# Score products of layers 2 to 4 as pairs of row tiles in plain fp32

### What does this kernel compute?

```python
# L1: 128 queries, 256 keys
attn = jnp.einsum('bkhd,bnhd->bhkn', q, kmat) / DH          # 16 heads of 16
attn = jax.nn.softmax(masked(attn)); attn_out = jnp.einsum('bhkn,bnhd->bkhd', attn, v)
# then out projection + residual, rmsnorm, gelu MLP + residual
# L2
scores = jnp.einsum('bhqd,bhkd->bhqk', q, k) * scale        # 16 heads of 16
# softmax, values, projection, layer norm, gelu MLP
# L3: four query heads g share each key head k
scores = jnp.einsum('bkgld,bksd->bkgls', q, k) * scale      # d = 8
# softmax, values, projection, layer norm
```

### Which lines change?

L1's queries are spread over 2 slots of a head pair instead of 8, L2's keys over 4 instead of 8, and L3's keys over 4 instead of 8, and once instead of for a high and a low part. A product now contracts over the 32 rows (L1, L3) or 64 rows (L2) that hold its heads, and the two halves of a unit go to two different row tiles and banks, issued alternately. L3's products are plain fp32; the split of its keys and queries is gone, with VectorE's four operations for each batch element. The scores of a unit are issued together once both halves of the unit before have been read; half units that stood apart in TensorE's stream are joined at the later place.

```diff
             def scores(layer, b, u):
                 n = number(layer, b, u)
-                for half in halves:
-                    if n > N0:
-                        pe.wait_ge(scaled_halves, 2 * (n - 1 - N0) + half + 1)
-                    (scores1, scores2, scores3)[layer - 1](b, u, half).then_inc(scores_halves, 1)
+                if n > N0:
+                    pe.wait_ge(scaled_halves, 2 * (n - N0))
+                for mm in (scores1, scores2, scores3)[layer - 1](b, u):
+                    mm.then_inc(scores_halves, 1)
...
-            def scores1(b, u, half):
+            def quadrant(g):
+                return slice(g * ROW_TILE, (g + 1) * ROW_TILE)
+            def scores1(b, u):
...
-                for j in range(2):
-                    mm = pe.matmul(ps_s[:, 0, half, j * KEYS1:(j + 1) * KEYS1],
-                                   q_m[:, b, t, part * 4 + half * 2 + j, :], ks[:, b, t, :], start=True, stop=True)
+                for e in range(2):
+                    for half in range(2):
+                        own = quadrant(part * 2 + half)
+                        last[half] = pe.matmul(ps_s[:, 0, half, e * KEYS1:(e + 1) * KEYS1], q_m[own, b, t, e, :],
+                                               ks[own, b, t, :], start=True, stop=True)
...
-                return pe.matmul(ps_s[:, 0, half, :], qs[:, b, t, :],
-                                 k_m2[:, b, t, half * 4:half * 4 + 4, :].rearrange("p h i -> p (h i)"),
-                                 start=True, stop=True)
+                return [pe.matmul(ps_s[:, 0, half, :], qs[HALF[half], b, t, :],
+                                  k_m2[HALF[half], b, t].rearrange("p h i -> p (h i)"), start=True, stop=True)
+                        for half in range(2)]
...
-                for k, part in enumerate((k_hi_m, k_lo_m)):
-                    mm = pe.matmul(ps_s[:, 0, half, :], q_st[:, b, g, :], part[:, b, half * 512:(half + 1) * 512],
-                                   start=k == 0, stop=k == 1)
+                for half in range(2):
+                    own = quadrant(e * 2 + half)
+                    last[half] = pe.matmul(ps_s[:, 0, half, :], q_st[own, b, pair, :],
+                                           k_m3[own, b].rearrange("p h s -> p (h s)"), start=True, stop=True)
...
-            scores(1, 1, 1, (0,))
             values(1, 0, 3)
-            scores(1, 1, 1, (1,))
+            scores(1, 1, 1)
             x1(0)
-            scores(1, 1, 2, (0,))
             turn(1, 1, 0)
             out_product(1, 0)
             values(1, 1, 0)
-            scores(1, 1, 2, (1,))
+            scores(1, 1, 2)
...
             outer(2, 1, 0)
-            scores(3, 0, 1, (0,))
             outer(2, 1, 1)
-            scores(3, 0, 1, (1,))
+            scores(3, 0, 1)
...
-            scores(3, 0, 3, (0,))
             turn(3, 0, 1)
-            scores(3, 0, 3, (1,))
+            scores(3, 0, 3)
...
-            copy_q3(0)          # VectorE, likewise copy_q3(1): four subtractions of the high part
...
-                for g in range(GR3):                     # ScalarE's copy_q3
-                    own = HALF[g % 2]
-                    ins = nc.scalar.activation(q_st[own, b, g, :], ...)
-                ins.then_inc(q3_hi_ready[b], 1)
+                for pair in range(GR3 // 2):
+                    ins = nc.scalar.activation(q_st[:, b, pair, :], src[:, pair * TOK:(pair + 1) * TOK], ACT.Identity,
+                                               bias=col_of("bq", pair), scale=1.0)
+                copied(f"q3_{b}", ins)
...
-            def spread(dst, src):
+            def spread(dst, src, mask, n):
                 return nc.gpsimd.tensor_tensor(
-                    dst, src[:, None, :].broadcast_to([P, HT, TOK]),
-                    col[:, COLS["head_mask"]:COLS["head_mask"] + HT].unsqueeze(2).broadcast_to([P, HT, TOK]), ALU.mult)
+                    dst, src[:, None, :].broadcast_to([P, n, TOK]),
+                    col[:, COLS[mask]:COLS[mask] + n].unsqueeze(2).broadcast_to([P, n, TOK]), ALU.mult)
```

More of the change, by code:

```diff
@@ L40 @@
 KV3, DH3, GR3 = 8, 8, 4
+ROW_TILE = 32
+QUAD3 = ROW_TILE // DH3
 SCALE3 = float(DH3) ** -0.5
@@ L70 @@
                         ("ln1_w", 2), ("ln1_b", 2), ("q_b2", 2), ("k_b2", 2), ("ln2_w", 2), ("ln2_b", 2),
-                        ("fc_b", IC), ("bq", GR3), ("bk", 1), ("head_mask", HT), ("q1_mask", HT),
-                        ("kv_mask", KV3)])
+                        ("fc_b", IC), ("bq", GR3 // 2), ("bk", 1), ("head_mask", 2), ("half_mask", 4), ("q1_mask", 2),
+                        ("kv_mask", QUAD3)])
 ROWS, N_ROWS = offsets([("bo0", P), ("v_b1", 2 * FEAT), ("out_b", FEAT), ("mlp_b2", FEAT), ("v_b2", FEAT),
@@ L157, in xattn_stack @@
         carve = carver()
-        q_m = carve("q_m", [B, FC, HT, TOK])
+        q_m = carve("q_m", [B, FC, 2, TOK])
+        carve("unused", [B * FC * (HT - 2) * TOK])
         gelu_t = carve("gelu_t", [B, IC, TOK])
-        k_m2 = carve("k_m2", [B, FC, HT, TOK])
-        q_st = carve("q_st", [B, GR3, TOK], F32R)
+        k_m2 = carve("k_m2", [B, FC, 4, TOK])
+        q_st = carve("q_st", [B, GR3 // 2, TOK])
+        k_m3 = carve("k_m3", [B, QUAD3, TOK])
         m2_w = carve("m2_w", [2 * FC * INNER])
-        k_hi_m = carve("k_hi_m", [B, KV3 * TOK], F32R)
-        k_lo_m = carve("k_lo_m", [B, KV3 * TOK], F32R)
         v0 = sb("v0", [P, 2, B, CH * P])
@@ L213, in xattn_stack @@
         vpad3 = sb("vpad3", [P, B, KV3, 32])
-        k3_hi = sb("k3_hi", [P, B * TOK], F32R)
-        k3_lo = sb("k3_lo", [P, B * TOK])
+        ks3 = sb("ks3", [P, B * TOK])
         lat_t = sb("lat_t", [P, B, FC, TOK])
@@ L305, in xattn_stack @@
         k3_m_ready = per_batch("k3_m_ready")
-        q3_hi_ready = per_batch("q3_hi_ready")
         final_scaled = per_batch("final_scaled")
         final_ready = per_batch("final_ready")
-        k3_hi_ready = sem("k3_hi_ready")
         w_first_hi = sem("w_first_hi")
@@ L545, in _, with scores @@
             out0(PAIRS - 2, PAIRS, 0)
-            def scores(layer, b, u, halves=(0, 1)):
+            def scores(layer, b, u):
                 n = number(layer, b, u)
-                for half in halves:
-                    if n > N0:
-                        pe.wait_ge(scaled_halves, 2 * (n - 1 - N0) + half + 1)
-                    (scores1, scores2, scores3)[layer - 1](b, u, half).then_inc(scores_halves, 1)
+                if n > N0:
+                    pe.wait_ge(scaled_halves, 2 * (n - N0))
+                for mm in (scores1, scores2, scores3)[layer - 1](b, u):
+                    mm.then_inc(scores_halves, 1)
             def turn(layer, b, u, halves=(0, 1)):
@@ L605, in scores1 @@
                 copied(f"k1_{b}")
-                for j in range(2):
-                    mm = pe.matmul(ps_s[:, 0, half, j * KEYS1:(j + 1) * KEYS1],
-                                   q_m[:, b, t, part * 4 + half * 2 + j, :], ks[:, b, t, :], start=True, stop=True)
-                return mm
+                last = [None, None]
+                for e in range(2):
[3 more added lines that the diff above has]
+                                               ks[own, b, t, :], start=True, stop=True)
+                return last
             def values1(n, b, u):
@@ L695, in q2, with scores2 @@
                 project(f"q2_{b}", lambda c, t: a2_w[:, 0, c, t * P:(t + 1) * P], FC, lambda c: lat_t[:, b, c, :], TOK)
-            def scores2(b, t, half):
+            def scores2(b, t):
                 copied(f"q2_{b}")
                 pe.wait_ge(k_m2_ready[b], t + 1)
-                return pe.matmul(ps_s[:, 0, half, :], qs[:, b, t, :],
-                                 k_m2[:, b, t, half * 4:half * 4 + 4, :].rearrange("p h i -> p (h i)"),
-                                 start=True, stop=True)
+                return [pe.matmul(ps_s[:, 0, half, :], qs[HALF[half], b, t, :],
+                                  k_m2[HALF[half], b, t].rearrange("p h i -> p (h i)"), start=True, stop=True)
+                        for half in range(2)]
             def values2(n, b, t):
@@ L733, in q3, with scores3 @@
                 end(f"q3_{b}", mm)
-            def scores3(b, g, half):
+            def scores3(b, g):
                 copied(f"q3_{b}")
                 pe.wait_ge(k3_m_ready[b], 1)
-                for k, part in enumerate((k_hi_m, k_lo_m)):
-                    mm = pe.matmul(ps_s[:, 0, half, :], q_st[:, b, g, :], part[:, b, half * 512:(half + 1) * 512],
-                                   start=k == 0, stop=k == 1)
-                return mm
+                pair, e = divmod(g, 2)
+                last = [None, None]
+                for half in range(2):
+                    own = quadrant(e * 2 + half)
+                    last[half] = pe.matmul(ps_s[:, 0, half, :], q_st[own, b, pair, :],
+                                           k_m3[own, b].rearrange("p h s -> p (h s)"), start=True, stop=True)
+                return last
             def values3(n, b, g):
@@ L1125, in spread_q1 @@
```

(39 more changed lines are left out.)

### What did one profiled run look like?

One profiled execution on the slowest core, in us unless ns is written; L12 is line 12 of the kernel. 1 busy time (PEld: TensorE's weight loads), 2 busy tenths in 40 slices (PEclk: granted clock), 3 DMA queues, 4 the chain that ended last, 5 costly groups with the idle time before them and its releaser, 6 DMA issues.

```text
span 254.9 us, 5358 instructions; the slowest of 8 cores (252.5 to 254.9 us)
## 1 busy us (share of the span) xinstructions
PE 232.1 (91%) x2122; PEld 188.8 (74%) x2122; DVE 160.2 (63%) x308; ACT 148.4 (58%) x412; POOL 84.2 (33%) x76
## 2 busy tenths in 40 slices
PE   7599999999999999899999999999989999787661
PEld 2498888878888788797878788787749788655550
DVE  2238566455666453357998961837793449999943
ACT  3248476576766645326755686036659159989910
POOL 6044274744637414420300228676020301000101
PEclk9679999999999999999999999999999999999995
DMA  5999519406200000000993000000000000000000
GB/s 129 286 360 324 156 17 254 129 16 171 90 0 3 0 4 0 3 0 0 269 278 118 1 3 3 0 0 3 0 1 3 0 3 0 4 0 3 0 23 21
DMA packets 4696, 17.02 MB, mean 67 GB/s; under 512 B 704, under 2 KB 2496, under 8 KB 4032
## 3 DMA queue, kind: packets, MB, share of 16 engines
q1 hardware_dynamic: 4672, 16.68, 22.0%
HBM read 16.42 MB, written 0.26 MB: 65 GB/s over the span
## 4 chain that ended last, share of the span: by engine, by line
PE 75%; DVE 15%; ACT 4%; DMA 3%; issue 2%; SPq 0%; POOLq 0%; ACTq 0%; POOL 0%; DVEq 0%
PE ps_w L416 11%; PE ps_t L477 6%; PE ps_w L428 6%; PE ps_s L607 6%; PE ps_s L445 6%; PE ps_t L467 6%; PE ps_t L568 4%; DVE probs L1083 4%; PE ps_w L660 4%; DVE negmax L1091 3%; PE ps_w L669 3%; PE ps_s L622 3%; PE ps_s L669 3%; DMA z_raw<-ctx_dram 3%; PE ps_w L499 3%; DVE sums_inv L1098 2%
## 5 line engine op out<-in xcount | busy, mean ns | idle before, releaser
L1535 ACT ACTIVATE probs<-probs,negmax 128x128 f32<-128x128 f32 (+1 forms) x128 | 44.0, 418 | 15.4 <-DVE negmax L1091 15.1
L1702 POOL TENSOR_TENSOR probs<-probs,rsum 128x1024 f32<-128x1024 f32 (+1 forms) x16 | 29.4, 1840 | 40.2 <-DVE rsum L954 39.5
L1484 ACT ACTIVATE probs<-ps_s,negmax 128x256 f32<-128x256 f32 x64 | 29.6, 480 | 2.1 <-DVE negmax L959 1.8
L1542 ACT COPY pt<-ps_t 128x512 f32<-128x512 f32 x40 | 21.6, 582 | 13.9 <-PE ps_t L568 13.6
L1098 DVE RECIPROCAL sums_inv<-ps_s 64x128 f32<-64x128 f32 (+1 forms) x20 | 19.1, 956 | 15.3 <-PE ps_s L624 7.5
L1091 DVE TENSOR_REDUCE negmax<-probs 128x4 f32<-128x512 f32 (+1 forms) x40 | 26.6, 673 | 0.6
L416 PE MATMUL ps_w<-z_hi,w_hi 128*128 128x256 f32 x64 | 20.6, 322 | 3.4 <-DVE z_lo L980 3.0
L568 PE MATMUL ps_t<-ident,probs 128*128 128x128 f32 x160 | 21.9, 277 | 0.6 <-ACT probs L1535 0.6
L568 PEld LDWEIGHTS ps_t<-ident,probs 128*128 128x128 f32 x160 | 17.9, 141 | 4.8 <-issue 2.4
L1083 DVE SCALAR_TENSOR_TENSOR probs<-ps_s,mask_t 128x512 f32<-128x512 f32 x24 | 16.4, 683 | 6.6 <-PE ps_s L700 3.8
L1692 POOL TENSOR_TENSOR w_lo<-w_raw,w_hi 128x1024 fp32r<-128x1024 f32 x7 | 16.6, 2371 | 11.5 <-ACT w_hi L1463 11.5
(11 more groups left out here) (165 smaller groups left out, 531.6 us busy)
## 6 DMA issues: line engine op xcount, KB each, us to landing
w_raw<-w_dram SPq DMA_DIRECT2D x7, 768.0 KB, 6.6
m_w<-wm_dram SPq DMA_DIRECT2D x2, 2048.0 KB, 13.6
a_w<-wa_dram SPq DMA_DIRECT2D x2, 1024.0 KB, 10.6
row<-rows_dram SPq DMA_DIRECT2D x1, 1376.0 KB, 12.6
w_raw<-w_dram SPq DMA_DIRECT2D x3, 256.0 KB, 7.7
a_w<-wa_dram SPq DMA_DIRECT2D x1, 704.0 KB, 8.5
wo<-wo_t_dram SPq DMA_DIRECT2D x1, 512.0 KB, 13.0
z_raw<-x_dram SPq DMA_DIRECT2D x1, 256.0 KB, 2.8
```

What stands on the lines that cost most here:

```text
L1484: ins = nc.scalar.activation(probs[:, slot, j * LEN:(j + 1) * LEN], ps_s[:, n % 2, h, it * LEN:(it + 1) * LEN], ACT.Exp, bias=negmax[:, sl ...
L1535: ins = nc.scalar.activation(part, part, ACT.Exp, bias=negmax[:, n % 4, j:j + 1], scale=1.0)
L1702: nc.gpsimd.tensor_tensor(pv, pv, rsum[:, n % 4, first:4].unsqueeze(2).broadcast_to(list(pv.shape)), ALU.mult).then_inc(probs_ready, 1)
```

### How fast was the old version?

| | |
|---|---|
| Time, median of 3 runs | 256.48 us (255.51 to 256.56) |
| Profiled execution, its own time | 256.72 us |
| Its span on the slowest core | 254.9 us (cores: 252.5 to 254.9) |
| TensorE matmul busy | 232.1 us (91%) |
| VectorE busy | 160.2 us (63%) |
| ScalarE busy | 148.4 us (58%) |
| GpSimd busy | 84.2 us (33%) |
| Chain that ended last | TensorE 75%, VectorE 15%, ScalarE 4% of the span |
| Lines of the score products, busy | L607 (L1) 16.3 us; L700 (L2) 7.6 us; L739 (L3) 13.8 us |

### Did it help?

The kernel now needs 4.2% more time.

The kernel became slower: the ratio of its time to the time before is 1.042 (95% interval 1.038 to 1.046), about 267 us against 255.9. Its profiled execution took 266.9 us, with spans of 258.4 to 265.1 us on the eight cores (before: 252.5 to 254.9).

What follows compares the result with a forecast made beforehand. TensorE bounds the chain almost without a gap to about 178 us, VectorE close behind in the second layer and setting the fourth's pace. Gains 3.5, 2.0 and 0.4 sum to 5.9: 256.5 - 5.9 = 250.6 us, 8 in 10 between 246.8 and 254.4.

Steps and rivals of the forecast that it cites:

- with a little lost to the joined half units: Second layer: a small unpriced loss, allowed for in taking its gain as 3.5 us.
- the first layer's fp32r pairs and the column tiles: Basis for overlap: six fp32r row-tile pairs took 0.91 us, eight fp32 records on two column tiles 1.01 us.
- My strongest rival: Plain fp32 row tiles don't overlap: second and third layers gain nothing, fourth-layer units cost 1.73 us; about 260 us, no chance given.
- The first two units' 1.7 us: Second layer: savings of two units' scores ahead of the stretch where VectorE is dense come through whole, 1.7 us.
- VectorE's dense stretch: Second layer, 121 to 147 us: VectorE 24.2 of 26 us busy; after it only its idle 1.8 and about 0.8 us winnable.
- The third layer's 2.0 us: Third layer: two units of its first batch element give 1.7 us, the others little; 2.0 us gained.
- The fourth layer was to gain 0.4 us: Fourth layer: second element's saved subtractions, less a scaling and a maximum moved behind the MLP, net 0.4 us.
- 1.4 us of subtractions: Fourth layer: four VectorE subtractions of 0.35 us saved per element; the second element's 1.4 us lie on the chain.
- a late unit: Fourth layer: scores(3,0,1) come after both MLP parts, moving a hidden scaling and maximum, about 1.3 us, behind them.

### Why was the prediction wrong?

I had forecast 250.6 us, 2.3% faster, with an 87% chance of faster. The kernel became 4.2% slower.

**The main cause is the order of the work that came with the row tiles, not the products.** With that order put into the kernel before, and its full-height products kept, the ratio was 1.041, against 1.042 for the whole change. Its two parts, each alone, gave 1.028 (four half units joined at their later places) and 1.013 (a unit's scores wait until both halves of the unit before are read). With the tiles kept and the old order put back in the second and third layers, the stretch of the second layer (from the normalised input of the second batch element to the first element's MLP sum) went from 45.5 back to 38.7 us in the median, its length before, and the kernel took 259.2 us. Part of what the order costs comes through TensorE's clock, below.

**The step that failed** is the half sentence "with a little lost to the joined half units". It priced the order at almost nothing in the second layer and gave no reason for it. VectorE was 93% busy there, and the prediction used that only to limit what could be gained. It was the sign of a loss: with one pair of score banks the two engines form a ring, VectorE was kept dense by half units that came early, and a half unit that comes late leaves it waiting. With full-height products and TensorE's clock at full level, late places cost 3.8 us of that stretch (VectorE waited 1.3 and 2.6 us for scores, where it had waited for none) and the wait for both halves 2.3 us.

**The clock, which the prediction did not have.** Before, the granted clock of TensorE stayed at its upper level (1.00, 2.4 GHz) from 100 to 215 us on all cores. After, it fell to the lower one (0.50, 1.2 GHz) on every core for some time in the second layer; on the slowest core it followed a stretch of 5 us in which TensorE was busy 3.5. With useless products in TensorE's longest waits the clock stayed at 1.00 there, the second layer's stretch took 42.5 us on every core instead of 44.1 to 49.5, and the ratio fell from 1.042 to 1.024: the clock is over 4 us of the loss (1.8% of 256 us). That is not all of it. After the change the clock also fell on six cores in the fourth layer, where it had stayed up before until the last 10 us. The Trainium skill's page "TensorE: Matmul & The Clock Gate" says in the part "The HAM clock gate" that the clock is gated by how busy the array has lately been; the traces agree, since filling the waits held the clock. What is not separated is how much the height of the products adds. In the second layer of one profiled execution each, full-height products in the new order let it fall on four cores of eight, for some 3 us, row tiles in the old order on three (and on two others in the third layer), and both together on all eight, for 3 to 17 us.

**The row tiles overlap**, as forecast from the first layer's fp32r pairs and the column tiles, but a unit took 1.06 to 1.18 us and not 0.9: 0.55 to 0.67 saved instead of 0.85. The Trainium skill's page "TensorE: Matmul & The Clock Gate" says in its part "Packing small matmuls" that products on different row tiles run at once; the 1.06 us against 1.73 agree. My strongest rival, tiles that do not overlap, was thus wrong, and its 260 us would have been nearer the result by accident.

**The first two units' 1.7 us did not come either**, though it looks so. I had forecast that the first two units' cheaper scores, ahead of VectorE's dense stretch, would come through whole. The normalised input of the second element (`h_t`) was indeed ready at 120.2 instead of 122.0 us (medians over the cores). But most of that lead is there before the first changed product. VectorE on core 0, before and after:

```profile
104.94 0.72 DVE L1063 TENSOR_SCALAR h_t<-ps_w,mv,rstd 128x128 f32<-128x128 f32 x2
122.21 0.72 DVE L1063 TENSOR_SCALAR h_t<-ps_w,mv,rstd 128x128 f32<-128x128 f32 x2
...
102.87 0.72 DVE L1068 TENSOR_SCALAR h_t<-ps_w,mv,rstd 128x128 f32<-128x128 f32 x2
119.65 0.73 DVE L1068 TENSOR_SCALAR h_t<-ps_w,mv,rstd 128x128 f32<-128x128 f32 x2
```

From the first element's mark to the second's it is 17.3 us before and 16.8 after, on every core: 0.5 us from the tiles. The first mark itself differs as much between kernels that are alike up to there: its median was 103.5 us with full-height products and only the places of four half units changed, 104.7 in the kernel before.

**The third layer's 2.0 us did not come**: the stretch to its first element's MLP sum went from 41.6 to 41.3 us. On the path, scores of the first unit stood between the two parts of the MLP. After the change (TensorE, core 7):

```profile
172.73 1.13 PE L706 MATMUL ps_s<-k_m,qs 64*128 64x512 f32 x4
174.07 3.72 PE L675 MATMUL ps_s<-m_w,gelu_t 128*128 128x256 f32 x16 [0.22 <-ACTq L1567]
```

The product that follows now waits for ScalarE's gelus, which ended at about 174 us, so part of the saving is idle time. And the second unit's scores, 0.67 us cheaper, have VectorE's own operations behind them: in the chain of waits after the change (core 2) VectorE runs without a gap from the MLP's sum at 185.3 us to the end of a unit's maximum at 188.2, and ScalarE's exponentials follow. The chain before had TensorE there, yet 1.2 us less of TensorE's work in the two units made the stretch only 0.3 us shorter: VectorE and ScalarE stood right behind it.

**The fourth layer was to gain 0.4 us and lost 2.3 ahead of the second element's MLP sum.** Its own terms, 1.4 us of subtractions saved less 1.3 us for a late unit, add up to 0.1 and not 0.4. The late unit was seen, and priced at a scaling and a maximum that move behind the MLP. The stretch between the two elements' MLP sums took 13.6 us instead of 11.3: VectorE on core 7 before,

```profile
211.38 0.69 DVE L1083 SCALAR_TENSOR_TENSOR probs<-ps_s,amask 128x512 f32<-128x512 f32 x1 [0.17 <-PE ps_s L739]
213.10 0.42 DVE L1183 TENSOR_TENSOR stage_y<-ps_s,res_m 128x256 f32<-128x256 f32 x1 [0.32 <-PE ps_s L669]
```

and after:

```profile
217.10 0.69 DVE L1088 SCALAR_TENSOR_TENSOR probs<-ps_s,amask 128x512 f32<-128x512 f32 x1 [2.23 <-PE ps_s L748]
217.82 0.69 DVE L1096 TENSOR_REDUCE negmax<-probs 128x4 f32<-128x512 f32 x1
218.43 0.42 DVE L1188 TENSOR_TENSOR stage_y<-ps_s,res_m 128x256 f32<-128x256 f32 x1
225.13 0.69 DVE L1088 SCALAR_TENSOR_TENSOR probs<-ps_s,amask 128x512 f32<-128x512 f32 x1 [0.75 <-PE ps_s L748]
240.00 1.29 DVE L1088 SCALAR_TENSOR_TENSOR probs<-ps_s,amask 128x512 f32<-128x512 f32 x2 [0.64 <-PE ps_s L748]
```

On core 5 after the change, the work of the row at 240.00:

```profile
244.39 1.29 DVE L1088 SCALAR_TENSOR_TENSOR probs<-ps_s,amask 128x512 f32<-128x512 f32 x2
```

The sum `stage_y` was ready when the MLP was; now it stands in VectorE's stream behind the scaling and the maximum of a unit whose scores come after the MLP. What the prediction left out is the scores' own time: some 1.1 us until any half is there, where the first half had taken about 0.45. With the late places but full-height fp32r products this stretch cost 1.3 us more, the price of the forecast, so the other 0.9 us belongs to the tiled fp32 product.

The four subtractions saved on VectorE (1.4 us) were to show in the next stretch, from that sum to the first output. It took 28.1 us before on every core. After, it took 27.6 us on the two cores whose clock stayed up there (2 and 5) and 28.2 to 29.5 on the six whose clock fell between 235 and 245 us. So 0.5 us of the 1.4 came: waits of 0.75 us (225.13 above) and 0.16 us for the tiled scores took the rest. The clock took that half microsecond again and more: the wait of 0.64 us at 240.00 on core 7 follows its low clock from 236 to 239 us, and core 5 does not have it.

**Not settled:** with the tiles and the old order in the second and third layers the kernel still took 3.8 us more than before. The fourth layer's late unit is 2.3 of it on every core; the tiles' 0.5 and 0.3 us ahead of it count against that. The rest is not traced to its end: the clock fell for some time on every core of that kernel, in the second, third or fourth layer, and its two slowest cores were also among the last to have the second element's input ready. Why the clock falls there almost without waits was not tried by itself. No kernel with the old order in all three layers and pairs of tiles was run, so what the tiles alone could gain is open.

### What carries over to other kernels?

Where two engines hand one buffer back and forth, the time of a piece of work is worth less than when its first part arrives: before joining two half steps, ask what the other engine does while the whole one is awaited, and count that as a loss even if the engine that issues it has slack. An engine that is 93% busy beside one that never waits may be kept dense by exactly the early pieces that the change removes. And a change that takes work from TensorE and leaves it waiting can pay with its clock: look at the granted clock of every core before believing in slack.

### What did the runs show of the hardware?

- Pairs of plain fp32 products on two row tiles and banks overlap, but not fully: eight records of 256 columns took 1.06 to 1.18 us, against 1.73 at full height, and four of 512 columns 1.06 to 1.18 against 1.72.
- One stretch of work of the same kernel took 44.1 to 49.5 us on the eight cores, and what set the cores apart was TensorE's granted clock; with 15 useless products (0.43 us each, 6.5 us) in its waits every core took 42.5.
- A fall of the granted clock to 0.50 for 3 to 4 us in the third layer cost about 1.6 us wherever it came: with row tiles and the old order, with the joined units at their early places, and with useless products in the waits, the stretch took 42.8 to 43.0 us on the twelve cores whose clock fell there, and 41.3 on the other twelve.
